# Reordering the table parts, the copies of x and the last look-up's loads in the first six blocks of a pairwise interaction kernel

### Which function is being tuned?

```python
e = stack([tbl_f[ids[:, f]] for f in range(40)], axis=1)      # 512 x 40 x 64
z[b, p] = sum_de e[b, i_p, d] * W[p, d, e] * e[b, j_p, e]     # 780 pairs
h = relu(concat([z, dense_ctx]) @ W_top1 + b_top1)            # 512
h = relu(h @ W_top2 + b_top2)                                 # 256
y = h @ W_top3                                                # 512 x 1
```

### What does the change do?

- ScalarE's `cut(s)` becomes `cut_hi(s)` and `cut_mid(s)`, which stand apart. The high and middle parts of look-up 1 stay ahead of x of block 0. The high part of look-up 2 stays ahead of x of block 1; its middle part stands behind that copy. Look-up 3's high part moves from block 5 up to ahead of x of block 4, its middle part behind that copy.
- The quarters of block 1 move from slot 0 to slot 2, behind x of block 2; those of block 2 move from slot 1 to slot 2.
- VectorE's rest is a `cut_rest(s)` of its own. For look-up 3 it moves from slot 8 to slot 6 (`rest_slot`); the low part then comes ahead of all eight one-hots (`CUT_LO`). For look-ups 1 and 2 VectorE's order is unchanged.
- In `load_small` the table is issued ahead of the ids; `load_small(1)` is issued ahead of ident; `load_small(3)` stands behind piece 1 of the weights, not piece 2.

```diff
-CUT_AT = {0: 1, 1: 2, 5: 3}
+CUT_HI = {0: 1, 1: 2, 4: 3}
+CUT_MID = {0: 1}
+CUT_MID_BEHIND = {1: 2, 4: 3}
+CUT_LO = [None, 2, 2, 0]
...
+def rest_slot(k):
+    return 0 if k < 4 else item_slot(k) - 4
...
 def xq_slot(k, c):
+    if k in (1, 2):
+        return 2
     return item_slot(k) + (1 + c if k >= 6 else 0)
...
             def load_small(s):
+                sp.dma_start(small_sb[:, 2 * s:2 * s + 2, :, :],
+                             small[:, 2 * s:2 * s + 2, :, :]).then_inc(small_in[s], 16)
                 sp.dma_start(ids_bc[:, 2 * s:2 * s + 2, :],
                              ids_small[:, 2 * s:2 * s + 2, :]).then_inc(ids_bc_in[s], 16)
-                sp.dma_start(small_sb[:, 2 * s:2 * s + 2, :, :],
-                             small[:, 2 * s:2 * s + 2, :, :]).then_inc(small_in[s], 16)
...
+            load_small(1)
             sp.dma_start(ident_sb[:, :], ident).then_inc(ident_in, 16)
-            load_small(1)
             load_w(0)
...
-                if q == 2:
+                if q == 1:
                     load_small(3)
...
-            def cut(s):
-                of = small_sb[:, 2 * s:2 * s + 2, :, :]
+            def cut_hi(s):
                 act.wait_ge(small_in[s], 16)
-                act.activation(parts[s][:, 0, :, :, :], of, ACT.Copy).then_inc(hi_ready, 1)
+                act.activation(parts[s][:, 0, :, :, :], small_sb[:, 2 * s:2 * s + 2, :, :],
+                               ACT.Copy).then_inc(hi_ready, 1)
+            def cut_mid(s):
                 act.wait_ge(rest_ready, s)
-                act.activation(parts[s][:, 1, :, :, :], of, ACT.Copy).then_inc(mid_ready, 1)
+                act.activation(parts[s][:, 1, :, :, :], small_sb[:, 2 * s:2 * s + 2, :, :],
+                               ACT.Copy).then_inc(mid_ready, 1)
...
-                        if k in CUT_AT:
-                            cut(CUT_AT[k])
+                        if k in CUT_HI:
+                            cut_hi(CUT_HI[k])
+                        if k in CUT_MID:
+                            cut_mid(CUT_MID[k])
                         take_rows(k)
+                        if k in CUT_MID_BEHIND:
+                            cut_mid(CUT_MID_BEHIND[k])
...
+            def cut_rest(s):
+                of = small_sb[:, 2 * s:2 * s + 2, :, :]
+                dve.wait_ge(hi_ready, s)
+                dve.tensor_tensor(of, of, parts[s][:, 0, :, :, :], ALU.subtract).then_inc(rest_ready, 1)
+
             def look_up(s):
                 of = small_sb[:, 2 * s:2 * s + 2, :, :]
-                if s:
-                    dve.wait_ge(hi_ready, s)
-                    dve.tensor_tensor(of, of, parts[s][:, 0, :, :, :], ALU.subtract).then_inc(rest_ready, 1)
                 for c in range(TC):
-                    if s and c == 2:
+                    if c == CUT_LO[s]:
                         dve.wait_ge(mid_ready, s)
...
                 for s, k in enumerate(SMALL_BLOCKS):
+                    if s and rest_slot(k) == n:
+                        cut_rest(s)
                     if look_up_slot(k) == n:
                         look_up(s)
```

### Where does the old version spend its time?

One profiled execution on the slowest core, in us unless ns is written; L12 is line 12 of the kernel. 1 busy time (PEld: TensorE's weight loads), 2 busy tenths in 40 slices (PEclk: granted clock), 3 DMA queues, 4 the chain that ended last, 5 costly groups with the idle time before them and its releaser, 6 DMA issues.

```text
span 342.4 us, 5226 instructions
## 1 busy us (share of the span) xinstructions
PE 327.8 (96%) x1622; PEld 113.5 (33%) x1622; DVE 267.7 (78%) x254; ACT 200.1 (58%) x1140; POOL 218.4 (64%) x172
## 2 busy tenths in 40 slices
PE   7888979999999998999999999999999899999997
PEld 3243233333333332333233323333333233233342
DVE  3988799787887878888998998878989869879030
ACT  1454723333132689458999986659967738656131
POOL 5666456646555654557896789889977697676000
PEclk9999999999999999999999999999999999999999
DMA  7745321312312222021851220203203000000000
GB/s 187 271 151 185 99 79 19 113 23 80 113 42 61 82 53 83 15 81 44 277 164 39 85 88 0 79 12 100 75 1 109 17 0 2 0 1 0 2 1 0
DMA packets 11325, 24.25 MB, mean 71 GB/s; under 512 B 3601, under 2 KB 4369, under 8 KB 11170
## 3 DMA queue, kind: packets, MB, share of 16 engines
q1 hardware_dynamic: 7058, 19.72, 17.5%
q0 software_dynamic: 4096, 4.20, 6.0%
q10 hardware_dynamic: 144, 0.00, 0.0%
HBM read 23.91 MB, written 0.00 MB: 70 GB/s over the span
## 4 chain that ended last, share of the span: by engine, by line
PE 76%; ACT 9%; POOL 6%; DMA 4%; issue 3%; DVE 2%; SPq 0%; POOLq 0%
PE u L625 36%; PE zp L646 16%; PE u L613 6%; PE u L682 4%; ACT prod L511 4%; POOL gath L446 4%; PE xp L589 3%; PE xp L660 3%; ACT xq_part L495 3%; POOL prod L454 2%; PE xp L572 2%; PE u L721 2%; DMA gath<-in_tbl,ids_sb 2%; PE u L602 2%; DMA late<-in_small 1%
## 5 line engine op out<-in xcount | busy, mean ns | idle before, releaser
L784 DVE TENSOR_TENSOR prod<-u,xq_part 128x1024 f32<-128x1024 f32 x148 | 173.9, 1217 | 29.9 <-PE u L625 27.3
L446 POOL DMA_INDIRECT gath<-in_tbl,ids_sb x128 | 124.3, 971 | 80.4 <-DMA gath<-in_tbl,ids_sb 47.2
L625 PE MATMUL u<-xt,w_ring 64*128 64x512 f32 x632 | 160.5, 616 | 3.7 <-ACT xt L489 2.5
L511 ACT ACTIVATE prod<-prod 128x64 f32<-128x64 f32 x512 | 122.7, 242 | 22.9 <-DVE prod L765 14.6
L454 POOL TENSOR_TENSOR prod<-prod 128x1024 f32<-128x1024 f32 x40 | 94.0, 2370 | 16.8 <-DVE prod L784 16.6
L511 ACT ACTIVATION_READ_ACCUMULATOR prod<-prod 128x1 f32 x512 | 96.2, 188 | 0.9 <-issue 0.9
L625 PEld LDWEIGHTS u<-xt,w_ring 64*128 64x128 f32 x632 | 54.0, 185 | 96.2 <-issue 48.5
L646 PE MATMUL zp<-prod,sel_sb 128*32 128x512 f32 x492 | 63.4, 600 | 1.6 <-POOL prod L454 1.6
L495 ACT ACTIVATE xq_part<-xt 32x512 f32<-32x512 f32 x72 | 45.2, 627 | 1.8
L765 DVE TENSOR_TENSOR prod<-u,gath 128x1024 f32<-128x1024 f32 x32 | 38.9, 1216 | 4.7 <-PE u L613 4.7
L489 ACT ACTIVATE xt<-xp 128x512 f32<-128x512 f32 x20 | 11.9, 593 | 51.7 <-PE xp L572 36.8
(11 more groups left out here) (39 smaller groups left out, 113.9 us busy)
## 6 DMA issues: line engine op xcount, KB each, us to landing
w_ring<-in_w_cell SPq DMA_DIRECT2D x20, 512.0 KB
late<-in_ids_small SPq DMA_DIRECT2D x4, 512.0 KB, 4.9
gath<-in_tbl,ids_sb POOLq DMA_INDIRECT x128
wide_w<-in_w_wide SPq DMA_DIRECT2D x8, 256.0 KB
late<-in_w_top SPq DMA_DIRECT2D x1, 1792.0 KB, 9.6
late<-in_small SPq DMA_DIRECT2D x3, 512.0 KB
late<-in_small SPq DMA_DIRECT2D x2, 256.0 KB
late<-in_w_top SPq DMA_DIRECT2D x1, 512.0 KB, 8.9
```

The source lines that it names most:

```text
L446: pool.indirect_dma_start(gath[:, place, t, half, :], None, tables[f], bass.IndirectOffsetOnAxis(ap=ids_sb[:, t, f:f + 1], axis=0),).then_ ...
L511: total = act.activation(part, part, ACT.Copy, accum_out=zw_sb[:, t, 2 * HF * j + pair:2 * HF * j + pair + 1])
L625: mm = pe.matmul(u[:, n % UR, a, :], w_ring[rows, q % RW, at * P:(at + 1) * P], xt[rows, moving % XR, :], start=True, stop=True)
L784: dve.tensor_tensor(prod[:, n % PR, :, :], u[:, n % UR, :, :], x, ALU.mult).then_inc(prod_ready, 1)
```

### What were the times without the change?

| | |
|---|---|
| median of 3 runs | 344.07 us (342.62 to 344.12) |
| the profiled execution | 344.23 us, of which the span from the first to the last instruction is 342.4 |
| granted TensorE clock | 1.000 |
| TensorE matmul busy | 327.8 us (96%) |
| VectorE busy | 267.7 us (78%) |
| ScalarE busy | 200.1 us (58%) |
| GpSimd busy | 218.4 us (64%) |

### What did the forecast say?

Bound: a chain of hand-offs up to 52.6 us, then a queue of TensorE work. A 6.1 us lead, capped at 5.8 by GpSimd's folds, less 0.1, saves 5.7: 338.4 against the median; range 337.0 to 341.0.

### What happened to the run time?

Change in run time: -1.1%.

| | before | after |
|---|---|---|
| median, 12 executions each | 343.65 us (341.74 to 345.15) | 338.93 us (338.13 to 341.48) |
| ratio | | 0.9889 (0.9867 to 0.9910) |
| profiled execution / its span | 344.23 / 342.4 | 340.52 / 338.7 |

The change makes the kernel 4.7 us faster by the medians, 3.8 us by the ratio. The forecast was 338.4, a saving of 5.7.

The account below looks back on a forecast made before the run.

Parts of the forecast that it names:

- the cap: Batch 22's sum, near 171 us: GpSimd's folds finish only at 171.3, limiting TensorE's gain there to 5.8 us.
- The chain of the first blocks: Hand-offs up to block 5: block 1's product at 15.66 us, block 3's at 24.6, block 5's from 40.9 to 46.5.
- 6.1 us by this point: End of block 5's product: forecast at 46.5 us where it had been 52.6.
- I take 0.1 later: GpSimd's gather chain up to the first fold: assumed 0.1 us later, making the saving 5.7 us.
- my bound of 1.5: GpSimd's gather chain: at most 1.5 us later, for two more collisions with one-hots; the other bound was 0.5 sooner.
- POOL pins it: Rival, chance 0.15: gather collisions make GpSimd 1 to 3 us later at 167 us; saving 2.8 to 4.8 us.
- my own mark: Sign at 171 us: if TensorE's wait for GpSimd's fold is over 0.7 us, GpSimd's gather chain limits the saving.
- It catches up: GpSimd after batch 22's folds: it has 7.7 us of waits for VectorE to give up over the stretch to 258 us.
- The granted clock is 1.00, so no term of it enters: All stretches: TensorE's clock stands at the 2.4 GHz level, so the forecast holds no clock term.
- Loads land no sooner: Rival, chance 0.12, at the first loads: the swaps bring no earlier landing; saving 5.1 us, time 339.0.
- Given back: Rival, chance 0.09, after 52.6 us: VectorE or ScalarE at its limit melts the lead to under 1.7 us; 342.4 to 344.
- Slower: Rival, chance 0.03: gather chain ends over 7.5 us later at 157 us, delaying batch 22's sum; say 346.5 us.

Follow-up runs that it names:

- the second profile: The unchanged kernel before, profiled a second time: 342.06 us, span 340.2.
- the folds' order alone: Kernel before with three of GpSimd's folds moved ahead of a half block of gathers, nothing else: ratio 0.9954, full-clock executions 340.1 to 340.4 us.
- both fold waits gone: Changed kernel with three of GpSimd's folds moved ahead of a half block of gathers: 334.91 us, ratio 0.9734.
- the run with the additions: Changed kernel with nine float32 additions of two SBUF operands on VectorE ahead of slot 32's multiply: one execution, 345.5 us.

### Why was the prediction right, and where not?

The number was 0.5 us off the median and inside the range, and the mechanism was the one described: a lead won in the first blocks, capped by GpSimd's fold of batch 22. That the number came so near is in part luck. Both the lead and the cap were reckoned from one execution in which TensorE had some 2 us of idle time of its own and GpSimd's first fold, at 156.99 us, was 2.0 us later than in the second profile. GpSimd's chain in the changed kernels is later by about as much, so the cap in absolute time came out: batch 22's sum forecast for 171.4, measured at 171.38. The same working on the second profile would have put the folds' end at 169.3, the saving at 5.3 and the time at 336.8 us (an estimate from its rows), 2.1 us too low.

**The chain of the first blocks: right, to tenths.** Counted from the start of the first product, I had block 1's product at 7.8, block 2's transposes at 14.1, block 3's product at 16.7, block 5's at 33.0 and its end at 38.6. Measured: 7.79, 14.15, 16.80, 32.73, 38.11. What was off is the first product's own start: 8.91 us, and 8.3 to 9.5 in the other profiles of changed kernels, where the earlier trace rows was worked out from 7.87. The trace says where that comes from. Here, and in most profiles, the product starts as soon as the warm-up ends, five matmuls on zeros (ten records) that stand ahead of it; the first line is of the kernel before, the second of the kernel after:

```profile
1.99 5.96 PE L690 MATMUL u<-prod 128*128 128x512 f32 x10 [1.99 <-DVE prod L786]
1.99 6.99 PE L709 MATMUL u<-prod 128*128 128x512 f32 x10 [1.99 <-DVE prod L807]
```

The same ten records take 5.96 to 7.61 us over all the profiles: single ones between 1.22 us at first and 0.59 at the end, and how many are long differs. The granted clock reads 1.00 throughout, so no row tells the reason. Kernels with the old loads have the long form too, 7.58 (x's order alone, product at 9.50) and 7.39 (the folds' order alone, 9.31), so it isn't the change. The kernel before bears a late start (9.31, and block 5's product at 46.53 all the same): its waits before block 1's product and block 2's transposes get shorter instead, 0.70 and 0.84 us in place of 1.35 and 1.62. The changed one passes it on: block 3's product starts 16.8 us behind the first in it and in five of its seven variants, 17.1 and 17.25 in the other two.

**"6.1 us by this point" was 4.8.** Against the second profile of before, block 5's product ended at 51.83 and now at 47.02. Of the difference 0.76 is the first profile's own delay, 1.04 the late first product; 0.5 came back at look-up 3. My sum was made against one execution of 344.23 us when the kernel's full-clock middle is 342.2, so the saving forecast, 5.7, was too large by about what that execution had extra.

**The cap: right in place and mechanism, too small in size.** I had batch 22's folds done at 171.3; they were at 171.2, and TensorE stood until 171.38. I gave the cap 0.3 us; the wait was 1.31 here and 0.77 to 1.55 in four of its variants. Two things were mis-sized. First, TensorE came sooner than my sum had it, at 170.07 and not at 171.1: 5.6 us of lead at block 5's end against the first profile, and 1.5 us of idle time between there and batch 22 that only that execution had. Second, "I take 0.1 later" for GpSimd's chain. Against the profile that I used it held, 156.99 both times; against the kernel as it usually runs it is the step that failed. The first fold starts at 156.3 to 157.8 in the six kernels that have both the swaps and x's order (mean 156.9) and at 154.4 to 155.4 in five others (mean 155.0), so some 2 us later. None of the three parts alone makes it late (154.4 to 155.2). That is past my bound of 1.5, and it is the rival "POOL pins it": by my own mark, a wait over 0.7 us, that rival is what happened, though I had given it 0.15, and its price of 2.8 to 4.8 saved holds the 3.8 of full clock and the 4.7 of the medians.

What makes the chain late is open. Summed up to the first fold, the waits for landings are 1.2 us longer in the six than in the five, the gathers themselves 0.7 us, and 1.2 of the 2 us are there by 52 us, beside the first blocks. It isn't look-up 3's load or look-up 3's place by itself. That one-hots and additions of two SBUF operands make the gathers beside them longer by some tenths each is shown; what lengthens the landings is not. The Trainium skill (SBUF — State Buffer, Who interferes with whom) names two-port operations such as the one-hots as what holds GpSimd up, and infers that tensor_tensor leaves the making of descriptors alone, since it takes only the read side of the port pair; here the additions cost the gathers as much, 0.98 against 0.95 us, so one execution of each speaks against that inference.

**"It catches up" was wrong.** I saw the order of the folds cost something at 171 us alone. GpSimd's waits for VectorE between 156 and 258 us did shrink, from 7.7 to 2.0 us in all, as that step had it, but they aren't what the later sum hangs on. The sum near 269 us waits for a fold that stands behind two half blocks of gathers, in the kernel before too (1.59 and 1.85 us at 274.24 and 272.08), and in the changed one 1.5 to 2.1. With that fold alone moved, the changed kernel's full-clock middle falls from 338.4 to 336.95.

**"The granted clock is 1.00, so no term of it enters" was wrong.** The profile I read was an execution without a halved stretch. In four profiles a single wait of TensorE of 1.78 to 2.32 us was followed by half clock, which cost 1.6 to 1.7 us where it fell on block 5's product. The change takes some of these waits away: 11 of 17, 10 of 21 and 8 of 16 executions of before had a lower clock, 4 of 12 after, 0 of 6 with both fold waits gone too. That fits the medians moving by more, 4.7, than the full-clock executions, 3.8; it isn't shown apart from the scatter, and two kernels with parts of the change have more of them (4 of 6 with x's order alone, 10 of 12 with look-up 3 as before). The Trainium skill (TensorE: Matmul & The Clock Gate, Part 1: The HAM clock gate) says that the clock follows TensorE's recent activity and falls after idle time; the runs agree, but with a chance in it: a wait of 2.3 to 2.5 us before block 5's product was followed by half clock in two profiles (2.31 and 2.32 us) and not in four others (2.31, 2.32, 2.32 and 2.46).

**Single parts.** "Loads land no sooner" (0.12) falls: the swaps gave 1.3 us alone, where I had 0.7. "Given back" falls: TensorE had no other wait. "Slower" falls: the chain of gathers was some 2 us late, not 7.5.

### What carries over to other kernels?

When work ahead of a saturated engine is sped up, look for the queues that don't move with it, one that paces itself on its own landings above all: its first hand-over to the saturated engine caps the lead, and a reorder of that queue is then worth more than before (3.5 us here, 1.9 without the lead). Make the sum against a second profile of the kernel before: 2 us of the first belonged to one execution. A wait of 2.3 us on TensorE cost 4.0 where the clock fell behind it, so the short waits far down the program are worth the same care as those at the start.

### What I had not expected of the hardware

TensorE's clock at half level behind single waits of about 2 us (1.78 to 2.32), in a part of the executions only, at a price of 1.6 to 1.7 us (7.06 and 6.95 for 5.37 us of matmuls). The warm-up's ten records took 5.96 to 7.61 us with a granted clock of 1.00. Once, in the first profile of before, VectorE stood 1.24 us at 127.33 us although the fill that it needed, which started at 125.89, was done by about 127.0; the second profile doesn't show it and its cause is open. And in the run with the additions one gather at 40.65 us took 6.68 us in place of 0.95; the longest in any other profile took 2.22.
